# Token stage: one inverse-root chain for two turns, normalisation three turns behind, loops written out

## What was changed

The inverse roots of two turns (16 batches) are computed by one chain over 16 columns, at the end of VectorE's part of every second turn; the last two turns have a chain each. `rstd` and `shift` have two buffers. ScalarE normalises turn i-3 in turn i instead of turn i-2; the last two turns are normalised behind all the projections. The loops of ScalarE and VectorE are written out for all turns, so addresses and awaited counts are constants; TensorE and SyncE keep their loops.

```diff
@@ -174,11 +174,17 @@
         s_lo = sb("s_lo", [P, STEP, 2 * CC * T], F32R)
         h1 = xn
         stats = sb("stats", [T, 2 * STEP, 6])
-        mv = sb("mv", [T, 2 * STEP, 2])
-        var = sb("var", [T, 2 * STEP])
-        rstd = sb("rstd", [T, 2 * STEP])
-        newton = sb("newton", [T, 2 * STEP])
-        shift = sb("shift", [T, 2 * STEP])
+        mv = sb("mv", [T, 4 * STEP, 2])
+        var = sb("var", [T, 4 * STEP])
+        rstd = [sb(f"rstd{n}", [T, 4 * STEP]) for n in range(2)]
+        newton = sb("newton", [T, 4 * STEP])
+        shift = [sb(f"shift{n}", [T, 4 * STEP]) for n in range(2)]
+
+        together = [(i, i + 1) for i in range(0, TURNS - 2, 2)] + [(TURNS - 2,), (TURNS - 1,)]
+
+        def place_of(i):
+            g = next(n for n, turns in enumerate(together) if i in turns)
+            return g, 2 * STEP * (i - together[g][0])
 
 
         far_space = ExitStack()
@@ -407,16 +413,17 @@
                           allow_slow_non_contiguous=True).then_inc(modes_in, 16)
 
             def normalise(i, k):
+                g, at = place_of(i)
                 if k == 0:
-                    wait_apart(act, norm_ready, i + 1, passed_act)
+                    act.wait_ge(norm_ready, g + 1)
                 for j in range(2):
-                    n = 2 * k + j
-                    b = xn[:, :, bass.ds(2 * (i * STEP + k) + j, 1), :].rearrange("p q o c -> p q (o c)")
-                    act.activation(b, b, ACT.Identity, bias=shift[:, n:n + 1], scale=rstd[:, n:n + 1])\
+                    n = at + 2 * k + j
+                    b = xn[:, :, 2 * (i * STEP + k) + j, :]
+                    act.activation(b, b, ACT.Identity, bias=shift[g % 2][:, n:n + 1], scale=rstd[g % 2][:, n:n + 1])\
                        .then_inc(norm_done, 1)
 
-            def turn(i, conv=True, proj=True, norm=True):
-                if conv:
+            def turn(i):
+                if i < TURNS:
                     for k in range(STEP):
                         u = i * STEP + k
                         act.wait_ge(conv_done, u + 1)
@@ -424,28 +431,26 @@
                         wait(act, proj_done, u - STEP + 1)
                         act.activation(s_hi[:, k], ps_s[k][:, 0:2 * CC * T], ACT.Copy).then_inc(s_hi_ready, 1)
                 for k in range(STEP + 1):
-                    if norm and k < STEP:
-
-
-                        wait_apart(act, h1_stored[k], 16 * (i - 1), passed_act)
-                    if proj and k < STEP:
+                    if i >= 3 and k < STEP:
+                        act.wait_ge(h1_stored[k], 16 * (i - 1))
+                    if 0 < i <= TURNS and k < STEP:
                         v = (i - 1) * STEP + k
-                        wait_apart(act, proj_done, v + 1, passed_act)
-                        act.copy(h1[:, :, bass.ds(2 * v, 2), :], ps_h[k][0:T, :].rearrange("p (b q c) -> p q b c", b=2, q=NQ))\
+                        act.wait_ge(proj_done, v + 1)
+                        act.copy(h1[:, :, 2 * v:2 * v + 2, :], ps_h[k][0:T, :].rearrange("p (b q c) -> p q b c", b=2, q=NQ))\
                            .then_inc(h1_ready, 1)
-                    if norm and k > 0:
-
-                        normalise(i - 2, k - 1)
-
-            turn(0, proj=False, norm=False)
+                    if 3 <= i <= TURNS and k > 0:
+                        normalise(i - 3, k - 1)
+
+            turn(0)
             act.wait_ge(angles_ready, 1)
             act.activation(g["sin"][:], g["yi"][:], ACT.Sin).then_inc(sines_ready, 1)
             act.activation(g["cos"][:], g["t"][:], ACT.Sin).then_inc(sines_ready, 1)
-            turn(1, norm=False)
-            with act.Fori(2, TURNS) as i:
+            for i in range(1, TURNS + 1):
                 turn(i)
-            turn(TURNS, conv=False)
-            turn(TURNS + 1, conv=False, proj=False)
+            for i in (TURNS - 2, TURNS - 1):
+                for k in range(STEP):
+                    act.wait_ge(h1_stored[k], 16 * TURNS)
+                    normalise(i, k)
 
         @block.vector
         def _(dve):
@@ -528,40 +533,40 @@
                 ch.step(dve.tensor_tensor(m["ci"], m["ci"], m["t"], ALU.add))
                 dve.tensor_scalar(m["ci"], m["ci"], 2.0, None, ALU.mult).then_inc(modes_ready, 1)
 
-            def turn(i, conv=True, proj=True):
-                if conv:
+            def turn(i):
+                if i < TURNS:
                     for k in range(STEP):
                         u = i * STEP + k
                         dve.wait_ge(s_hi_ready, u + 1)
                         dve.tensor_tensor(s_lo[:, k], ps_s[k][:, 0:2 * CC * T], s_hi[:, k].bitcast(F32),
                                           ALU.subtract).then_inc(s_lo_ready, 1)
-                if proj:
+                if i > 0:
+                    gr, at = place_of(i - 1)
+                    wait(dve, aggr_done, 2 * STEP * (i - 1))
                     for k in range(STEP):
                         v = (i - 1) * STEP + k
-                        wait_apart(dve, h1_ready, v + 1, passed_dve)
+                        dve.wait_ge(h1_ready, v + 1)
                         for j in range(2):
-                            b = h1[:, :, bass.ds(2 * v + j, 1), :].rearrange("p q o c -> p q (o c)")
-                            dve.bn_stats(stats[:, 2 * k + j, :], b).then_inc(stats_done, 1)
-                    v = (i - 1) * STEP
-                    wait_apart(dve, stats_done, 2 * (v + STEP), passed_dve)
+                            dve.bn_stats(stats[:, 2 * k + j, :], h1[:, :, 2 * v + j, :]).then_inc(stats_done, 1)
+                    dve.wait_ge(stats_done, 2 * STEP * i)
                     for n in range(2 * STEP):
-                        dve.bn_aggr(mv[:, n, :], stats[:, n, :]).then_inc(aggr_done, 1)
-                    dve.wait_ge(aggr_done, 2 * (v + STEP))
-
-                    wait(dve, norm_done, 2 * v)
-                    ch = Chain(dve, rstd_chain, (i - 1) * RSTD_STEPS)
-                    rstd_steps(ch, dve, mv[:, :, 1], var[:], rstd[:], newton[:])
-                    dve.scalar_tensor_tensor(shift[:], mv[:, :, 0], -1.0, rstd[:], ALU.mult, ALU.mult)\
-                       .then_inc(norm_ready, 1)
-
-
-            turn(0, proj=False)
+                        dve.bn_aggr(mv[:, at + n, :], stats[:, n, :]).then_inc(aggr_done, 1)
+                    if i - 1 == together[gr][-1]:
+                        dve.wait_ge(aggr_done, 2 * STEP * i)
+                        if gr >= 2:
+                            dve.wait_ge(norm_done, 2 * STEP * (together[gr - 2][-1] + 1))
+                        ch = Chain(dve, rstd_chain, gr * RSTD_STEPS)
+                        n = slice(0, at + 2 * STEP)
+                        rstd_steps(ch, dve, mv[:, n, 1], var[:, n], rstd[gr % 2][:, n], newton[:, n])
+                        dve.scalar_tensor_tensor(shift[gr % 2][:, n], mv[:, n, 0], -1.0, rstd[gr % 2][:, n], ALU.mult, ALU.mult)\
+                           .then_inc(norm_ready, 1)
+
+            turn(0)
             angles()
             turn(1)
             modes()
-            with dve.Fori(2, TURNS) as i:
+            for i in range(2, TURNS + 1):
                 turn(i)
-            turn(TURNS, conv=False)
 
         @block.tensor
         def _(pe):
```

## What the kernel has to compute

```python
def _layernorm(x, axis=-1, eps=1e-05):
    m = jnp.mean(x, axis=axis, keepdims=True)
    v = jnp.var(x, axis=axis, keepdims=True)
    return (x - m) / jnp.sqrt(v + eps)

def _L0_tok_ref(x, Wv, bv, Wo, bo, decay_w):
    B, T, D = x.shape
    Hlen = decay_w.shape[0]
    x_pad = jnp.pad(x, ((0, 0), (Hlen, 0), (0, 0)))
    kernel = jnp.broadcast_to(decay_w[:, None, None], (Hlen, 1, D))
    s = jax.lax.conv_general_dilated(x_pad, kernel, window_strides=(1,), padding='VALID', dimension_numbers=('NWC', 'WIO', 'NWC'), feature_group_count=D)
    attended = s @ Wv.T + bv * jnp.sum(decay_w)
    return attended @ Wo.T + bo

h = _L0_tok_ref(x, L0_tok_Wv, L0_tok_bv, L0_tok_Wo, L0_tok_bo, L0_tok_decay_w)
h = h + _L0_attn_ref(_layernorm(h, axis=-1), ...)
h = h + _L0_ffn_ref(_layernorm(h, axis=-1), ...)
return h
```

## Where the time went without the edit

| | |
|---|---|
| time, median of 3 (lowest to highest) | 3174.49 us (3172.8 to 3181.87) |
| the profiled execution: time, span | 3182.66 us, 3180.9 us |
| TensorE busy / VectorE / ScalarE / GpSimd | 3037.1 / 2056.1 / 1046.8 / 1211.9 us |
| first 300 us: normalisations (128 on ScalarE) | 68.4 us |
| first 300 us: `s_lo` (64 on VectorE) | 40.7 us |
| first 300 us: statistics (128) and their aggregation (128) on VectorE | 45.1 and 10.3 us |
| first 300 us: the three repeated steps of the inverse roots (48 each) | 19.3, 16.8, 15.0 us |

### One profiled run, no edit

One profiled execution on the slowest core, in us unless ns is written; L12 is line 12 of the kernel. 1 busy time (PEld: TensorE's weight loads), 2 busy tenths in 40 slices (PEclk: granted clock), 3 DMA queues, 4 the chain that ended last, 5 costly groups with the idle time before them and its releaser, 6 DMA issues. The chain is left out here.

```text
span 3180.9 us, 49412 instructions
## 1 busy us (share of the span) xinstructions
PE 3037.1 (95%) x16147; PEld 2548.9 (80%) x16147; DVE 2056.1 (65%) x4401; ACT 1046.8 (33%) x1932; POOL 1211.9 (38%) x1042
## 2 busy tenths in 40 slices
PE   7887599999999999999999999999889999999998
PEld 6876488888888888888888888888668888888887
DVE  6878555655655655655655655655487788778875
ACT  3564333233233233233233333233233332233232
POOL 3931122222222222222222222222257667756755
PEclk8898799999999999999999999999889999999999
DMA  4567511121121121121111111111213432333232
GB/s 126 142 177 224 183 29 29 28 57 28 28 56 29 28 51 34 28 48 37 28 43 42 28 40 45 28 38 34 72 40 86 87 72 33 86 87 69 35 59 32
DMA packets 234208, 194.77 MB, mean 61 GB/s; under 512 B 84376, under 2 KB 226162, under 8 KB 230050
## 3 DMA queue, kind: packets, MB, share of 16 engines
q1 hardware_dynamic: 208012, 158.71, 18.5%
q0 software_dynamic: 24336, 34.68, 6.8%
q10 hardware_dynamic: 1766, 0.20, 0.0%
HBM read 101.41 MB, written 92.14 MB: 61 GB/s over the span
## 5 line engine op out<-in xcount | busy, mean ns | idle before, releaser
L90 PE MATMUL ps_m<-a_hi,w_hi 128*128 128x504 f32 x2048 | 807.3, 394 | 15.0 <-DVE w_lo L881 15.0
L92 PE MATMUL ps_m<-a_hi,w_lo 128*128 128x504 f32 x2048 | 795.8, 389 | 0.0
L91 PE MATMUL ps_m<-a_lo,w_hi 128*128 128x504 f32 x2048 | 795.6, 388 | 0.0
L1027 ACT ACTIVATE relu<-ps_m,rb 128x504 f32<-128x504 f32 x512 | 349.1, 683 | 1224.2 <-PE ps_m L92 1213.9
L996 POOL CAST a_part<-a_rest 128x504 bf16<-128x504 f32 x256 | 182.5, 713 | 1401.4 <-DVE a_rest L1156 1401.4
L90 PEld LDWEIGHTS ps_m<-a_hi,w_hi 128*128 128x128 f32 x2048 | 385.3, 188 | 93.1 <-DVE w_lo L881 15.4
L1153 DVE CAST a_part<-relu 128x504 bf16<-128x504 f32 x256 | 108.3, 423 | 532.7 <-ACT relu L1027 531.1
L92 PEld LDWEIGHTS ps_m<-a_hi,w_lo 128*128 128x128 f32 x2048 | 384.9, 188 | 80.1
L91 PEld LDWEIGHTS ps_m<-a_lo,w_hi 128*128 128x128 f32 x2048 | 385.5, 188 | 75.1
L1761 PE MATMUL ps_o<-d_w,d_a_hi 128*128 128x512 f32 x1216 | 429.8, 397 | 0.0
L1658 ACT ACTIVATE d_relu<-ps_d,d_b 128x512 f32<-128x512 f32 (+1 forms) x320 | 208.8, 665 | 559.5 <-PE ps_d L92 535.3
(11 more groups left out here) (268 smaller groups left out, 4597.3 us busy)
## 6 DMA issues: line engine op xcount, KB each, us to landing
rows_scratch<-rows SPq DMA_DIRECT2D x32, 608.0 KB, 6.9
d_rows<-rows_scratch SPq DMA_DIRECT2D x7, 2432.0 KB, 8.7
w_raw<-in_L_ffn_eW SPq DMA_DIRECT2D x16, 1024.0 KB, 11.2
h_scratch<-xn SPq DMA_DIRECT2D x64, 252.0 KB
result<-c_h SPq DMA_DIRECT2D x32, 504.0 KB
c_h<-h_scratch SPq DMA_DIRECT2D x31, 504.0 KB
c_y<-y_scratch SPq DMA_DIRECT2D x31, 504.0 KB
x_in<-in_x SPq DMA_DIRECT2D x64, 224.0 KB
```

The lines of the kernel that those rows point to most:

```text
L90: pe.matmul(out, w_hi, x_hi, start=start, stop=False)
L91: pe.matmul(out, w_hi, x_lo, start=False, stop=False)
L92: return pe.matmul(out, w_lo, x_hi, start=False, stop=stop)
L1027: act.activation(relu[:, t % RELU], ps_m[t % MM][:, 0:GT], ACT.Relu, bias=bias[:, t:t + 1]).then_inc(relu_done, 1)
```

## Expected

In the token stage TensorE bounds ordinary turns and VectorE, through late s_lo, the long ones. Gains of 7 us (waits), 2.4 us (first chain) and about 1 us (loop ends), tail 0, sum to -10 us: 3164 us, range 3153 to 3175.

## Measured

The kernel needs nearly the same time, 0.36% less.

| | time, median (lowest to highest) | ratio to before, 95% interval |
|---|---|---|
| before | 3176.11 us (3170.78 to 3181.87) | |
| changed | 3164.89 us (3162.49 to 3168.86) | 0.9964 [0.9955, 0.9973] |

The kernel became 11.2 us faster. The two traced executions are further apart than the medians, 3180.9 and 3160.9 us of span: the one of before, at 3182.66 us, lies just above the range of its row, the one of after, at 3163.00 us, near the lower end of its own. What the pair shows of the token stage is therefore the mechanism; the size is the medians' to give.

A forecast was written before the change was run, and what follows sets the result against it.

The forecast's parts named there:

- A chain over 16 columns costs hardly more than one over 8: VectorE's inverse-root chain, token stage: a chain over 16 columns has the same steps, so hardly more than 2.4 us alone.
- A chain of about 3 us hides; the late chains beside GpSimd's large products, three or four, stall as before: Token stage: about 3 us of chain hides behind TensorE's work; three or four beside GpSimd's large products stall much as before.
- 16 of the 23.3 us of waits stay, 7 us gained: TensorE's waits for s_lo between 60 and 230 us: of 23.3 us, 16 us stay and 7 us are gained.
- The first chain leaves the place ahead of the modes: 2.4 us: First inverse-root chain moves from ahead of the modes, where TensorE waited 7.31 us for s_lo: 2.4 us gained.
- Shorter issue at loop ends: about 1 us: Loops without register arithmetic and extra increments: shorter issue at their ends gains about 1 us.
- The tail counts 0: Token stage's end: ScalarE normalises 4.0 us more, but its 2.60 us wait for the last shift goes; counted as 0.

## Review

### Why the prediction was right, and where its terms were off

The forecast was 3164 us, 10 us faster than before; 3164.89 us were measured, 11.2 us faster by the medians of the comparison. The main cause is the one that it named: VectorE's chain of 12 small steps, stretched by GpSimd's products, held up `s_lo` and with it TensorE, and seven of sixteen chains are gone. A smaller part, 3.2 us by the start of turn 3 (of 16), has no stretching in it: the first chain, 2.4 us long, no longer stands between TensorE and its `s_lo`. TensorE's waits for `s_lo` between 60 and 230 us fell from 23.3 us in five waits to 12.6 us in three. With GpSimd's sums left out of the kernel before, its sixteen chains all kept, the waits for `s_lo` between 92 and 215 us fell from 20.4 to 1.7 us and the time to 3152.08 us. With the loops written out and the longer lag kept, but one chain for each turn again, the time was 3172.52 us against 3174.00 of the kernel before, measured beside it (ratio 0.9995, interval 0.9986 to 1.0004), and the waits were back at 20.3 us. The chip's side of it: a step that takes 0.17 us alone took 2.37 us where a GpSimd product of 2.39 us had begun 0.05 us earlier.

The Trainium skill, page "SBUF — State Buffer", section "Who interferes with whom", says that VectorE and GpSimd share a pair of ports, that this pair is an exclusive lock, and that a VectorE instruction with two inputs in SBUF contends for it with a GpSimd instruction that reads SBUF. By that rule a chain beside GpSimd pays up to a whole GpSimd instruction at a step, and the trace agrees with the 2.37 us beside 2.39, in a step that reads `newton` and `rstd`.

Step by step:

- *A chain over 16 columns costs hardly more than one over 8.* Right: 2.4 us over 8 columns, and over 16 2.5 us alone and 2.8 us beside short GpSimd work; and VectorE runs 84 instructions fewer.
- *A chain of about 3 us hides; the late chains beside GpSimd's large products, three or four, stall as before.* Right in kind: the chain of 2.8 us at 79 us stalled nothing, and three stalled, with 2.75, 5.97 and 3.93 us of wait. That the early chain met GpSimd products of 0.3 us, and not those of 1.3 us a few microseconds before, was not foreseen: without the merging a chain at 73 us met the long ones, took 5.4 us and cost TensorE 2.96 us.
- *16 of the 23.3 us of waits stay, 7 us gained.* Too small in this pair of traces: 12.6 us stayed, so the waits gave 10.7 us. Against the run with one chain for each turn, 20.3 us, they gave 7.7. And a term was missing: behind waits of 3.9 to 7.1 us for `s_lo` TensorE's granted clock was 0.54 to 0.57, and the convolution took 6.5 to 6.8 us for 3.73. Summed over the convolutions behind such waits, the excess over 3.73 us was 11.9 us before (5.32, 6.74, 6.78, 6.47 and 5.24 us) and 6.1 us after (3.84, 6.77 and 6.69), 5.8 us gained that the forecast priced at nothing.
- *The first chain leaves the place ahead of the modes: 2.4 us.* Right, slightly more: the wait fell from 7.31 to 4.70 us, the convolution behind it from 6.36 to 5.46, and turn 3 started 3.2 us earlier.
- *Shorter issue at loop ends: about 1 us.* Not shown. The run with written-out loops and 16 chains can't be told from the kernel before, and where GpSimd is idle, with its sums left out of both kernels, three turns took 31.0 us in loops and written out.
- *The tail counts 0.* Right: from ScalarE's first copy out of the last projections to the last normalisation 14.3 us before (234.82 to 249.11) and 13.8 us after (219.79 to 233.60). ScalarE has eight more normalisations there, but no longer waits for a shift.
- *Not foreseen: a give-back.* GpSimd's sums end at nearly the same time (182.4 us before, 180.3 after), but the convolutions are two turns further by then, and GpSimd's loads of `rows_in` (rows for the next stage), which went out in ones and twos as convolutions were done, go out five at once. `x_in`, the last turn's batches for TensorE, came 5.27 us late, and their convolution took 5.59 us. With these loads held back behind all convolutions the wait for `x_in` fell to 0.6 us, and ScalarE then waited 5.57 us for a store of `xn` instead.

The terms as the two traces have them: -2.6 (wait ahead of turn 3's convolutions) -0.9 (its clock) -10.7 (other waits for `s_lo`) -5.8 (their clock) +2.7 (waits for `x_in`, 3.1 to 5.8) +1.9 (the clock behind the late one) = -15.4 us, and the states stage delivered 15.5 us earlier. This is more than the medians' -11.2 us because the traced execution of before was a long one (3182.66 us, where the median is 3176.11).

The run with one chain for each turn was traced close to its median (3172.25 us, median 3172.52) and makes a fairer pair with the change (both have the loops written out, so that term is not in it): -2.5 (wait ahead of turn 3's convolutions, 7.15 to 4.70) -1.0 (its clock) -7.7 (other waits for `s_lo`) -3.5 (their clock) +3.5 (waits for `x_in`, 2.3 to 5.8) +1.9 (the clock behind the late one) = -9.3 us, and the states stage delivered 8.9 us earlier. There the forecast's own terms come out nearly as priced, 7.7 us for 7 and 2.5 for 2.4. The two that it had left out, 4.5 us gained by the clock and 5.4 us given back by the late `x_in`, nearly cancel, and that is luck.

The Trainium skill, page "TensorE: Matmul & The Clock Gate", section "Part 1: The HAM clock gate", says that idleness brings the throttled state and activity releases it; this case's stretches agree, with 0.54 in the convolution behind a wait of 5.97 us and 1.00 in the next turn.

Two things stay open. The run without the burst could not be told from the change by time (intervals 0.9946 to 0.9973 and 0.9955 to 0.9973), so what the give-back costs in most executions is not shown. And how much of the 11.2 us comes from the chains beside GpSimd's sums is not shown either: with the sums left out of both kernels, the changed one is still 9.9 us faster (3142.18 us for 3152.08). All of that is there by turn 8, 3.4 us of it from the first chain's place and nearly all the rest while GpSimd multiplies powers.

### What to carry to other kernels

A chain of small dependent VectorE steps beside long GpSimd instructions is to be counted by GpSimd's instruction length, not by its own: here 2.4 us became 5 to 10 us. Widening the chain from 8 to 16 columns cost 0.1 us, so try it over as many tiles at once as the buffers allow, and read the gain from the stretch in which GpSimd works: behind it the same change gave nothing. Price a wait of TensorE with the slow matmuls that follow it: here waits of 2.96 us and more were followed by 1.5 to 3.1 us of lost time. And when one engine gets ahead, ask which transfers then start together.

### What the runs showed of the hardware that was not expected

- A wait of 2.75 us was followed by a convolution of 3.84 us, one of 2.96 us by 5.32 us, one of 5.97 us by 6.77 us. The length of the wait alone does not settle it: with one chain for each turn, a wait of 2.38 us was followed by 5.46 us, one of 5.38 us by 5.50 us.
- Leaving out GpSimd's sums narrowed the changed kernel's times to 3141.31 to 3143.23 us; with them they spread over 3162.49 to 3168.86, and those of before over 3170.78 to 3181.87. In the kernel before, leaving them out did not: 3148.75 to 3156.25 us. So what makes the spread is not shown.
- The DMA engines delivered 279 GB/s at a busy share of 1.03 between 195 and 201 us, while TensorE waited for one load.
